# Low parts of the probabilities of head 1 on VectorE, of head 0 on GpSimd

## The chip, the cores and the metric

The kernel runs on all 8 cores of one Trainium2 chip. Each core has its own engines: TensorE multiplies matrices, VectorE, ScalarE and GpSimd work on elements, and SyncE issues the DMAs. The cores exchange nothing: each computes 256 of the 2048 output rows. The metric is the device time of the slowest core in microseconds (us), the median of several executions.

## The reference, cut to what matters

The computation is a graph transformer layer with 8 heads. `q`, `k` and `v` are reshaped, not transposed, into heads, so that a head is a block of rows. The adjacency is added twice, entries where it is zero are masked, and the result is a normalised residual.

```
n, d = x.shape                      # 2048, 256
h = Wq.shape[1] // d                # 8 heads
q = (x @ Wq).reshape(h, n, d)       # k and v likewise
a = jnp.einsum('hnd,hmd->hnm', q, k) * d ** -0.5 + adj + adj
a = jnp.where(adj == 0.0, -1000000.0, a)
a = jax.nn.softmax(a, axis=-1)
a = jnp.where(adj == 0.0, 0.0, a)
out = jnp.einsum('hnm,hmd->hnd', a, v).transpose(1, 0, 2).reshape(n, h * d)
x = layernorm(x + out @ Wout)
```

## The kernel before, in words

**High and low parts.** All products are made in float32 accuracy out of three products of split operands. An operand x is kept as a high part (x rounded to float32r by ScalarE) and a low part (x minus the high part), and a product is low times high, high times low and high times high (lines 588, 589 and 590). So nearly every operand costs one ScalarE instruction and one subtraction on VectorE or GpSimd.

**Tiling.** The heads are worked in four pairs (`PAIRS`), the 2048 key columns of a head in eight blocks, two blocks to a step: 4 steps to a pair (`GROUPS`), 16 steps `s` in all (`STEPS`). In step `s` a core makes four *groups* (`g`: query times weight block, 128 x 512 each), then four score tiles (`s`), each for 128 keys (`kt`) of one head of the pair (`h`), to which VectorE adds the adjacency (L844) and of which it keeps a running maximum (L851). Once a pair's maximum is known, the scores are shifted by it (`cut`, L883, VectorE), exponentiated (`exp`, L540, ScalarE), and split: the high part of a *probability* (`hi`, L548, ScalarE) and its low part (`lo`, L479 on GpSimd or L888 on VectorE), both into the tile `pt`. A step has four such chunks `c`: chunks 0 and 1 are head 0 of the pair, chunks 2 and 3 are head 1. Four *transfers* (`t`: probabilities times rows of x, two per head) and the weighing with Wv (`o`, into `ot_acc`) follow four steps after the scores. GpSimd also adds the exponentials into `running_sum` (`sum`, L467, 128 x 1024), splits loaded operands (L446) and prepares the masked argument (L493, L495).

**What sets the order.** Nothing is scheduled at run time. `schedule()` writes one list, `ITEMS`, by hand, and each engine walks the whole list and does the items that are its own, in that order. So an item that is made on another engine takes the place in that engine's queue which the list gives it. In the last three steps of a pair the low parts of the next step stand behind the scores of a step. The low parts of steps 4 and 8, the first steps of a pair, stand instead between the four groups of steps 8 and 12 (`halves(t, 0)` to `halves(t, 3)` in the branch `u == 0`).

**The ring.** Groups, scores, transfers and output parts all land in one ring of five PSUM banks (`RING`). TensorE may write the n-th of them when VectorE has finished with the (n - 5)-th: `pe.wait_ge(bank_free, BANK_NO[x] - RING + 1)`. VectorE gives a group's and a transfer's bank back with its low part (L822), a score's with the addition of the adjacency (L844), an output part's with the addition into `y` (L924). In step 8 the order in the ring is: two output parts, groups 1 to 4, two output parts, transfers 1 to 4, scores 1 to 4; so transfer 2 needs the bank of group 3, and transfer 3 that of group 4.

**Where the low parts are made.** `LOWS_ON` says it per step: VectorE in step 0 and in steps 12 to 15, GpSimd in steps 1 to 11. `wait_for_lo` counts the finished low parts on the engine that made them; TensorE waits for it before a transfer, VectorE before it writes the scores of four steps later into the same slot, and GpSimd before a sum in the steps whose low parts VectorE makes.

Of the kernel before, what the change touches and what calls it, by code (L numbers as in the profile page):

```python
# [20 lines left out]
KC = HIDDEN // P  # L21
# [3 lines left out]
PAIRS = HEADS // PAIR  # L25
GROUPS = BLOCKS // 2
STEPS = PAIRS * GROUPS
# [180 lines left out]
SUM_NO = {x: n for n, x in enumerate([x for x in ITEMS if x[0] in ("sum", "sumfold")])}  # L208
CHAINS = [x[1:] for x in ITEMS if x[0] == "top"]
DVE_SUM = ("sum", STEPS - 1, KC - 1)  # L210
LOWS_ON = ["dve" if s == 0 or s >= (PAIRS - 1) * GROUPS else "pool" for s in range(STEPS)]
SPLIT_NO = {n: k for k, n in enumerate([x[1] for x in ITEMS if x[0] == "split"])}
assert sorted(SPLIT_NO) == list(range(len(LOADS)))
assert len(set(ITEMS)) == len(ITEMS)
# [12 lines left out]
def build(nc, first, operands, x_res, adj, out):  # L227
# [3 lines left out]
    with ExitStack() as ctx:  # L231
# [3 lines left out]
        def sem(name):  # L235
            return ctx.enter_context(nc.semaphore(name))
# [68 lines left out]
        pt_ready = {"dve": sem("pt_ready_dve"), "pool": sem("pt_ready_pool")}  # L305
# [13 lines left out]
        def two(ap):  # L319
            return ap.rearrange("p (a b) -> p a b", a=2)  # L320
# [23 lines left out]
        def load_parts(n):  # L344
            kind, k = LOADS[n]
            if kind == "early":
                return [early_xt(part)[:, :, k % PAIR * ROWS:(k % PAIR + 1) * ROWS] for part in range(2)]
            if kind == "xt":
                return [xt[:, part, :, k % PAIR * ROWS:(k % PAIR + 1) * ROWS] for part in range(2)]
            if kind == "xr":  # L350
                return [xr[:, part, k % PAIR, :, :] for part in range(2)]
            if kind == "wq":
                return [wq_split[:, part, :, :] for part in range(2)]
            if kind == "wout":
                return [wout_of(k)[:, part, :, :] for part in range(2)]
            split = wk_split if kind == "wk" else wv_split
            return [split[:, part, :, k * HIDDEN:(k + 1) * HIDDEN] for part in range(2)]
# [4 lines left out]

        def wait_for_lo(eng, s, c):

            done = 4 * sum(LOWS_ON[m] == LOWS_ON[s] for m in range(s)) + c + 1
            eng.wait_ge(pt_ready[LOWS_ON[s]], done)

        def wout_of(h):

# [61 lines left out]
        @block.gpsimd  # L431
        def _(pool):
            nc.gpsimd.memset(ident[:, :], 0.0).then_inc(pool_step, 1)
            pool.wait_ge(pool_step, 1)
            nc.gpsimd.affine_select(out=ident[:, :], in_=ident[:, :], compare_op=ALU.not_equal, fill=1.0, base=0,
                                    pattern=[[-1, P]], channel_multiplier=1).then_inc(ident_ready, 1)
            nc.gpsimd.memset(ones[:, :], 1.0).then_inc(pool_step, 1)

            def lo_part(n):
                hi, lo = load_parts(n)  # L440
                if LOADS[n] == ("wv", 0):
                    pool.wait_ge(max_ready, 1)
                if LOADS[n] == ("wv", 1):
                    pool.wait_ge(top_ready, 1)
                pool.wait_ge(split_hi_ready, SPLIT_NO[n] + 1)
                nc.gpsimd.tensor_tensor(lo, two(raw_of(n)), hi.bitcast(F32), ALU.subtract  # L446
                                        ).then_inc(split_ready["pool"], 1)

            def add_mask(k):
                pool.wait_ge(mask_ready, k + 1)  # L450
                nc.gpsimd.tensor_tensor(bias[:, k, :], bias[:, k, :], masks[k % MASKS], ALU.add
                                        ).then_inc(bias_ready, 1)

            def sum_exponentials(x):
                s, kt = x[1:]
                p = s // GROUPS
                first = s % GROUPS == 0 and kt == 1
                if first and p:
                    pool.wait_ge(bank_full, BANK_NO["sums", p - 1] + 1)
                elif first:  # L460
                    pool.wait_ge(mask_counted, CHUNKS)
                else:
                    pool.wait_ge(pool_summed, SUM_NO[x])
                pool.wait_ge(exp_ready, 4 * (s + 1))
                if LOWS_ON[s] == "dve":
                    wait_for_lo(pool, min(s + 1, STEPS - 1) if s else s, 3)
                nc.gpsimd.tensor_tensor(running_sum[:, :, :, :], slots_of(s, 0) if first else running_sum[:, :, :, :],  # L467
                                        slots_of(s, kt), ALU.add).then_inc(pool_summed, 1)

            def fold_sums(x):  # L470
                pool.wait_ge(pool_summed, SUM_NO[x])
                nc.gpsimd.tensor_tensor(running_sum[:, :, 0, :], running_sum[:, :, 0, :], running_sum[:, :, 1, :],
                                        ALU.add).then_inc(pool_summed, 1)
                pool.wait_ge(pool_summed, SUM_NO[x] + 1)
                pool.sem_inc(sums_ready, 1)

            def lo_probability(s, c):
                pool.wait_ge(pt_hi_ready, s * 4 + c + 1)
                nc.gpsimd.tensor_tensor(pt[:, c, 1, :], scores[:, chunk_slot(s, c), :], pt[:, c, 0, :].bitcast(F32),  # L479
                                        ALU.subtract).then_inc(pt_ready["pool"], 1)  # L480

            def find_floor():
                pool.wait_ge(masked_ready, 1)
                nc.gpsimd.tensor_scalar(unmasked[:, :], masked[:, :], 0.0, None, ALU.is_equal).then_inc(pool_step, 1)
                pool.wait_ge(pool_step, 3)
                nc.gpsimd.tensor_scalar(floor[:, :], unmasked[:, :], NONE, MASKED / 2, ALU.mult, ALU.min
                                        ).then_inc(floor_ready, 1)

            def masked_argument(p):
                pool.wait_ge(top_ready, p + 1)  # L490
                if p:
                    pool.wait_ge(masked_exp_ready, p)
                nc.gpsimd.tensor_scalar(minus_top[:, :], top[:, :], -2.0, None, ALU.mult).then_inc(pool_step, 1)  # L493
                pool.wait_ge(pool_step, 4 + p)
                nc.gpsimd.tensor_scalar(masked_arg[:, :], minus_top[:, :], MASKED, 0.0, ALU.add, ALU.min  # L495
                                        ).then_inc(masked_arg_ready, 1)

            for x in ITEMS:
                if x[0] == "split" and splitter(x[1]) == "pool":
                    lo_part(x[1])  # L500
                elif x[0] == "mask":
                    add_mask(x[1])
                elif x[0] == "lo" and LOWS_ON[x[1]] == "pool":
                    lo_probability(*x[1:])
                elif x[0] == "sum" and x != DVE_SUM:
                    sum_exponentials(x)
                elif x[0] == "sumfold" and x[1] < PAIRS - 1:
                    fold_sums(x)
                elif x[0] == "floor":
                    find_floor()  # L510
                elif x[0] == "arg":
                    masked_argument(x[1])
# [289 lines left out]
        def _(dve):  # L802
# [131 lines left out]
            for x in ITEMS:  # L934
                if x[0] == "split" and splitter(x[1]) == "dve":
                    split_load(x[1])
                elif x[0] in SPLIT and ("rest", *x) not in ITEMS:
                    lo_part(x)
                elif x[0] == "rest":
                    lo_part(x[1:])  # L940
                elif x[0] == "mask":
                    make_mask(x[1])
                elif x[0] == "s":
                    bias_scores(x)
                elif x[0] == "peak":
                    peak(*x[1:])
                elif x[0] == "fold":
                    fold_max(x[2])
                elif x[0] == "top":
                    find_top(x)  # L950
                elif x[0] == "cut":
                    shift_scores(*x[1:])
                elif x[0] == "lo" and LOWS_ON[x[1]] == "dve":
                    lo_probability(*x[1:])
                elif x[0] == "sumfold" and x[1] == PAIRS - 1:
                    last_sums()
                elif x[0] == "sums":
                    sum_over_keys(x)
                elif x[0] == "denom":
                    invert_denominators(x[1])  # L960
                elif x[0] == "ot":
                    split_weighted(*x[1:])
                elif x[0] == "out":
                    add_output(x)
                    if x[1] == PAIRS - 1 and x[2] == 1:
                        variance(x)
# [40 lines left out]
```

## Time and profile before

| what | value |
|---|---|
| time, median of 3 runs (lowest) | 396.29 us (395.89) |
| the profiled execution: time, span of the slowest core | 396.16 us, 394.4 us |
| spans of the 8 cores | 392.5 to 394.4 us |
| TensorE busy | 385.5 us (98%) |
| VectorE busy | 270.1 us (68%) |
| ScalarE busy | 178.4 us (45%) |
| GpSimd busy | 196.0 us (50%) |
| GpSimd's low parts, L479 | 44, 70.3 us, 1629 ns each |
| GpSimd's sums, L467 | 23 + 4, 64.9 us, some 2400 ns each |

The third execution of the three took 432.83 us; it ran in a slower state of the chip and is left out of comparisons. The profile is one execution on the slowest core. A row of a timeline gives the start in us from the span's begin, the duration in us, the engine, the line, what is written from what, and in brackets the idle time of the engine before it and what ended that. The duration of an instruction is counted from when the engine has taken it up, so it holds the time in which the instruction itself waits for a port, and consecutive instructions of one engine overlap by some 0.1 us.

### The profile page before, as it was taken

What the parts mean: (1) busy time and instruction counts of PE and PEld (TensorE: products, weight loads), DVE (VectorE), ACT (ScalarE), POOL (GpSimd) and SP (SyncE); (2) the same over time, 40 slices, a digit from 0 to 9 for tenths busy, and PEclk for the clock granted to TensorE, in tenths of its full rate; (3) what the DMA queues carried; (4) which work ended last, traced back from release to release, by engine and by line L of the source; (5) the groups of instructions that cost most, each with busy time, mean ns of one, the idle gap of its engine ahead of it and who ended that gap; (6) DMA issues with size and microseconds to landing.
All of it is one profiled execution on the core that took longest, in us unless ns stands there. A gap on an engine that the chain in (4) does not pass through costs nothing.

```text
span 394.4 us, 4862 instructions; the slowest of 8 cores (392.5 to 394.4 us)
## 1 busy us (share of the span) xinstructions
PE 385.5 (98%) x1798; PEld 319.0 (81%) x1798; DVE 270.1 (68%) x397; ACT 178.4 (45%) x324; POOL 196.0 (50%) x133
## 2 busy tenths in 40 slices
PE   7999999999999999999999999999999999999994
PEld 6888877888888888888888888888888888878883
DVE  0787798956666587864857467786585648987546
ACT  2733317836173424734435233771615241775632
POOL 0494413693869621883654920579091842034350
PEclk9999999999999999999999999999999999999999
DMA  7932002110110121100000012010000001000000
GB/s 189 309 88 80 2 0 81 55 53 2 40 40 2 53 57 52 27 29 0 0 2 0 0 30 78 27 47 8 2 0 1 2 0 45 10 0 0 2 0 27
DMA packets 7638, 14.19 MB, mean 36 GB/s; under 512 B 832, under 2 KB 1344, under 8 KB 7616
## 3 DMA queue, kind: packets, MB, share of 16 engines
q1 hardware_dynamic: 7616, 13.90, 12.2%
q8 instruction: 14, 0.23, 0.3%
q14 instruction: 8, 0.07, 0.1%
HBM read 13.63 MB, written 0.26 MB: 35 GB/s over the span
## 4 chain that ended last, share of the span: by engine, by line
PE 92%; DVE 4%; DMA 2%; ACT 1%; issue 0%; POOL 0%; SPq 0%; DVEq 0%; ACTq 0%
PE ring L588 23%; PE ring L589 22%; PE ring L590 22%; PE ot_acc L588 7%; PE ot_acc L590 7%; PE ot_acc L589 7%; DMA scores<-first 2%; PE ring L760 1%; DVE running_max L851 1%; DVE y L924 1%; DVE scores L844 1%; PE ring L611 0%; DVE pt L888 0%; DVE tt L822 0%; PE shift_row L760 0%
## 5 line engine op out<-in xcount | busy, mean ns | idle before, releaser
L479 POOL TENSOR_TENSOR pt<-scores,pt 128x512 fp32r<-128x512 f32 x44 | 70.3, 1629 | 55.3 <-ACT pt L548 55.3
L822 DVE SCALAR_TENSOR_TENSOR tt<-ring,tt 128x512 fp32r<-128x512 f32 x72 | 49.6, 689 | 35.8 <-ACT tt L535 35.6
L822 DVE SCALAR_TENSOR_TENSOR gt<-ring,gt 128x512 fp32r<-128x512 f32 x56 | 38.3, 690 | 49.9 <-ACT gt L535 49.8
L535 ACT ACTIVATE gt<-ring 128x512 fp32r<-128x512 f32 x56 | 33.0, 595 | 83.7 <-PE ring L590 83.7
L535 ACT ACTIVATE tt<-ring 128x512 fp32r<-128x512 f32 x72 | 42.8, 598 | 60.9 <-PE ring L590 60.8
L467 POOL TENSOR_TENSOR running_sum<-running_sum,scores 128x1024 f32<-128x1024 f32 x23 | 55.2, 2398 | 11.9 <-DVE pt L888 10.9
L844 DVE TENSOR_TENSOR scores<-ring,bias 128x512 f32<-128x512 f32 x64 | 43.3, 689 | 14.1 <-PE ring L590 12.2
L588 PE MATMUL ot_acc<-tt,wv_split 128*128 128x512 f32 x128 | 50.4, 394 | 0.2 <-DVE tt L822 0.2
L588 PE MATMUL ring<-qt,wk_split 128*128 128x512 f32 (+1 forms) x128 | 49.9, 390 | 0.2 <-POOL wk_split L446 0.2
L588 PE MATMUL ring<-pt,xr 128*128 128x512 f32 x128 | 49.9, 390 | 0.0
L590 PE MATMUL ot_acc<-tt,wv_split 128*128 128x512 f32 x128 | 49.9, 390 | 0.0
L589 PE MATMUL ring<-pt,xr 128*128 128x512 f32 x128 | 49.8, 389 | 0.0
L589 PE MATMUL ot_acc<-tt,wv_split 128*128 128x512 f32 x128 | 49.8, 389 | 0.0
L590 PE MATMUL ring<-pt,xr 128*128 128x512 f32 x128 | 49.8, 389 | 0.0
L590 PE MATMUL ring<-qt,wk_split 128*128 128x512 f32 (+1 forms) x128 | 49.4, 386 | 0.0
L589 PE MATMUL ring<-qt,wk_split 128*128 128x512 f32 (+1 forms) x128 | 49.4, 386 | 0.0
L588 PE MATMUL ring<-gt,xt 128*128 128x512 f32 x112 | 43.9, 392 | 0.0
L590 PE MATMUL ring<-gt,xt 128*128 128x512 f32 x112 | 43.6, 389 | 0.0
L589 PE MATMUL ring<-gt,xt 128*128 128x512 f32 x112 | 43.6, 389 | 0.0
L540 ACT ACTIVATE scores<-scores 128x512 f32<-128x512 f32 x64 | 37.5, 625 | 11.4 <-DVE scores L883 11.1
L883 DVE TENSOR_TENSOR scores<-scores,shift_row 128x512 f32<-128x512 f32 x64 | 41.1, 679 | 1.9 <-PE shift_row L760 1.6
L851 DVE TENSOR_TENSOR running_max<-running_max,scores 128x1024 f32<-128x1024 f32 x24 | 40.2, 1673 | 0.8
(130 smaller groups left out, 623.0 us busy)
## 6 DMA issues: line engine op xcount, KB each, us to landing
raw<-operands SPq DMA_DIRECT2D x28, 256.0 KB, 2.7
scores<-operands SPq DMA_DIRECT2D x11, 256.0 KB, 8.1
bias<-adj SPq DMA_DIRECT2D x8, 256.0 KB, 8.9
scores<-first SPq DMA_DIRECT2D x2, 512.0 KB, 6.4
y<-x_res SPq DMA_DIRECT2D x1, 256.0 KB, 2.9
out<-y SPq DMA_DIRECT2D x2, 128.0 KB, 1.7
```

Source lines behind the costliest of these rows:

```text
L467: nc.gpsimd.tensor_tensor(running_sum[:, :, :, :], slots_of(s, 0) if first else running_sum[:, :, :, :], slots_of(s, kt), ALU.add).then_in ...
L479: nc.gpsimd.tensor_tensor(pt[:, c, 1, :], scores[:, chunk_slot(s, c), :], pt[:, c, 0, :].bitcast(F32), ALU.subtract).then_inc(pt_ready["po ...
L535: nc.scalar.activation(dst[0], src, ACT.Copy, scale=factor).then_inc(hi_ready, 1)
L540: nc.scalar.activation(scores[:, k, :], scores[:, k, :], ACT.Exp, scale=2.0).then_inc(exp_ready, 1)
L588: nc.tensor.matmul(dst, lhs(1), rhs(0), start=first, stop=False)
L589: nc.tensor.matmul(dst, lhs(0), rhs(1), start=False, stop=False)
L590: return nc.tensor.matmul(dst, lhs(0), rhs(0), start=False, stop=last)
L760: last = nc.tensor.transpose(dst[:, at:at + P], tile[:, h, 0, i * P:(i + 1) * P], ident[:, :])
L822: nc.vector.scalar_tensor_tensor(out=dst[1], in0=src, scalar=factor, in1=dst[0].bitcast(F32), op0=ALU.mult, op1=ALU.subtract).then_inc(ban ...
L844: nc.vector.tensor_tensor(scores[:, n, :], bank_of(x), bias[:, k, :], ALU.add).then_inc(bank_free, 1)
L851: settled(nc.vector.tensor_tensor(running_max[:, hs, :, :], slots_of(s, 0)[:, hs] if first else running_max[:, hs, :, :], slots_of(s, kt)[ ...
L883: nc.vector.tensor_tensor(two(scores[:, k, :]), two(scores[:, k, :]), row, ALU.subtract).then_inc(shifted, 1)
```

## The change

`LOWS_ON` now says the engine for each chunk of each step. In steps 1 to 11 the chunks 0 and 1 (head 0 of the pair) stay on GpSimd, and chunks 2 and 3 (head 1) are made by VectorE. Steps 0 and 12 to 15 are as before. `LOW_NO` numbers the low parts of each engine for `wait_for_lo`. The list `ITEMS` is the same.

```
-LOWS_ON = ["dve" if s == 0 or s >= (PAIRS - 1) * GROUPS else "pool" for s in range(STEPS)]
+LOWS_ON = [["dve" if s == 0 or s >= (PAIRS - 1) * GROUPS or c >= KC else "pool" for c in range(2 * KC)]
+           for s in range(STEPS)]
+LOW_NO = {(s, c): sum(LOWS_ON[m][k] == LOWS_ON[s][c] for m in range(s + 1) for k in range(2 * KC) if (m, k) <= (s, c))
+          for s in range(STEPS) for c in range(2 * KC)}
...
         def wait_for_lo(eng, s, c):
 
-            done = 4 * sum(LOWS_ON[m] == LOWS_ON[s] for m in range(s)) + c + 1
-            eng.wait_ge(pt_ready[LOWS_ON[s]], done)
+            eng.wait_ge(pt_ready[LOWS_ON[s][c]], LOW_NO[s, c])
...
-                if LOWS_ON[s] == "dve":
+                if LOWS_ON[s][0] == "dve":
                     wait_for_lo(pool, min(s + 1, STEPS - 1) if s else s, 3)
...
-                elif x[0] == "lo" and LOWS_ON[x[1]] == "pool":
+                elif x[0] == "lo" and LOWS_ON[x[1]][x[2]] == "pool":
                     lo_probability(*x[1:])
...
-                elif x[0] == "lo" and LOWS_ON[x[1]] == "dve":
+                elif x[0] == "lo" and LOWS_ON[x[1]][x[2]] == "dve":
                     lo_probability(*x[1:])
```

In the rows of the order, lines of the changed kernel are higher by 2 than those of the kernel before. This is VectorE's queue in step 8, from the low part of the first group (`gt`) to that of the first transfer (`tt`), before:

```order
L822 SCALAR_TENSOR_TENSOR gt<-ring,gt 128x512 [waits hi_ready]
L883 TENSOR_TENSOR scores<-scores,shift_row 128x512 [waits shift_full]
L822 SCALAR_TENSOR_TENSOR gt<-ring,gt 128x512 [waits hi_ready] x3
L924 SCALAR_TENSOR_TENSOR y<-ring,inv_denom,y 128x256 [waits bank_full,bank_free] x2
L822 SCALAR_TENSOR_TENSOR tt<-ring,tt 128x2x256 [waits hi_ready]
```

And the same place now:

```order
L824 SCALAR_TENSOR_TENSOR gt<-ring,gt 128x512 [waits hi_ready]
L885 TENSOR_TENSOR scores<-scores,shift_row 128x512 [waits shift_full]
L824 SCALAR_TENSOR_TENSOR gt<-ring,gt 128x512 [waits hi_ready]
L890 TENSOR_TENSOR pt<-scores,pt 128x512 [waits pt_hi_ready]
L824 SCALAR_TENSOR_TENSOR gt<-ring,gt 128x512 [waits hi_ready]
L890 TENSOR_TENSOR pt<-scores,pt 128x512 [waits pt_hi_ready]
L824 SCALAR_TENSOR_TENSOR gt<-ring,gt 128x512 [waits hi_ready]
L926 SCALAR_TENSOR_TENSOR y<-ring,inv_denom,y 128x256 [waits bank_full,bank_free] x2
L824 SCALAR_TENSOR_TENSOR tt<-ring,tt 128x2x256 [waits hi_ready]
```

The low part of chunk 2 now stands ahead of that of the third group, and the low part of chunk 3 ahead of that of the fourth. Each waits for ScalarE's high part of its chunk. Step 12 has the same rows.

This is GpSimd's queue at the same place and in the rest of step 8, before:

```order
L479 TENSOR_TENSOR pt<-scores,pt 128x512 [waits pt_hi_ready] x4
L467 TENSOR_TENSOR running_sum<-scores 128x1024 [waits exp_ready,bank_full]
L493 TENSOR_SCALAR minus_top<-top 128x4 [waits masked_exp_ready,top_ready]
L495 TENSOR_SCALAR masked_arg<-minus_top 128x4 [waits pool_step]
L446 TENSOR_TENSOR wout_split<-raw,wout_split 128x512 [waits split_hi_ready]
L479 TENSOR_TENSOR pt<-scores,pt 128x512 [waits pt_hi_ready] x4
L467 TENSOR_TENSOR running_sum<-running_sum,scores 128x1024 [waits exp_ready,pool_summed] x2
```

And now:

```order
L481 TENSOR_TENSOR pt<-scores,pt 128x512 [waits pt_hi_ready] x2
L469 TENSOR_TENSOR running_sum<-scores 128x1024 [waits exp_ready,bank_full]
L495 TENSOR_SCALAR minus_top<-top 128x4 [waits masked_exp_ready,top_ready]
L497 TENSOR_SCALAR masked_arg<-minus_top 128x4 [waits pool_step]
L448 TENSOR_TENSOR wout_split<-raw,wout_split 128x512 [waits split_hi_ready]
L481 TENSOR_TENSOR pt<-scores,pt 128x512 [waits pt_hi_ready] x2
L469 TENSOR_TENSOR running_sum<-running_sum,scores 128x1024 [waits exp_ready,pool_summed] x2
```

The sums follow directly on the low parts of chunk 1. They wait for the exponentials, and not for the low parts that VectorE makes.

This is VectorE's queue at the end of step 9, one of the nine steps of the other kind, before:

```order
L851 TENSOR_TENSOR running_max<-running_max,scores 128x1024 [waits bank_free]
L883 TENSOR_TENSOR scores<-scores,shift_row 128x512 [waits dve_step]
L883 TENSOR_TENSOR scores<-scores,shift_row 128x512 x3
L822 SCALAR_TENSOR_TENSOR gt<-ring,gt 128x512 [waits hi_ready] x4
L822 SCALAR_TENSOR_TENSOR tt<-ring,tt 128x2x256 [waits hi_ready] x4
```

And now:

```order
L853 TENSOR_TENSOR running_max<-running_max,scores 128x1024 [waits bank_free]
L890 TENSOR_TENSOR pt<-scores,pt 128x512 [waits pt_hi_ready,dve_step]
L890 TENSOR_TENSOR pt<-scores,pt 128x512 [waits pt_hi_ready]
L885 TENSOR_TENSOR scores<-scores,shift_row 128x512 x4
L824 SCALAR_TENSOR_TENSOR gt<-ring,gt 128x512 [waits hi_ready] x4
L824 SCALAR_TENSOR_TENSOR tt<-ring,tt 128x2x256 [waits hi_ready] x4
```

Both low parts stand between the running maximum and the four shifts.

## Rows read from the trace of the kernel before

**Rows 1.** The page's head, and busy us, share of the span, instructions.

```profile
span 394.4 us, 4862 instructions; the slowest of 8 cores (392.5 to 394.4 us)
PE 385.5 (98%) x1798; PEld 319.0 (81%) x1798; DVE 270.1 (68%) x397; ACT 178.4 (45%) x324; POOL 196.0 (50%) x133
```

**Rows 2.** Busy us by stretch: length, each engine, TensorE's granted clock, DMA share, GB/s.

```profile
core 4: us, PE busy (x) PEld busy (x) DVE busy (x) ACT busy (x) POOL busy (x), PEclk, DMA share, GB/s
...
60.00:152.00 92.00, 92.00 (x413) 75.72 (x412) 63.84 (x89) 44.84 (x83) 54.36 (x35) 1.00 0.16 46
152.00:176.00 24.00, 24.00 (x120) 20.37 (x119) 19.05 (x33) 14.49 (x28) 16.43 (x14) 1.00 0.09 24
176.00:246.00 70.00, 70.00 (x316) 57.92 (x315) 43.88 (x57) 26.83 (x48) 32.13 (x18) 1.00 0.05 15
246.00:270.00 24.00, 24.00 (x121) 20.37 (x119) 18.97 (x32) 15.08 (x29) 17.08 (x14) 1.00 0.13 34
270.00:337.00 67.00, 67.00 (x303) 55.46 (x301) 43.47 (x59) 24.81 (x45) 33.20 (x20) 1.00 0.03 8
```

**Rows 3.** TensorE's waits: who waited for whom, total us, times, longest.

```profile
PE ring L611 <- DMA scores<-first: 1.5, 2, 0.8
...
PE ot_acc L588 <- DVE tt L822: 0.2, 1, 0.2
```

**Rows 4.** Groups of low parts by line: count, busy us, mean ns, idle before.

```profile
L479 POOL TENSOR_TENSOR pt<-scores,pt 128x512 fp32r<-128x512 f32 x44 | 70.3, 1629 | 55.3 <-ACT pt L548 55.3
...
L888 DVE TENSOR_TENSOR pt<-scores,pt 128x512 fp32r<-128x512 f32 x20 | 12.8, 684 | 1.4 <-ACT pt L548 1.3
```

**Rows 5.** Timeline, GpSimd and VectorE: start us, us, engine, line, operation.

```profile
191.13 1.29 POOL L479 TENSOR_TENSOR pt<-scores,pt 128x512 fp32r<-128x512 f32 x1 [10.29 <-ACT pt L548]
...
191.41 2.10 DVE L851 TENSOR_TENSOR running_max<-running_max,scores 128x1024 f32<-128x1024 f32 x1
...
192.38 2.28 POOL L479 TENSOR_TENSOR pt<-scores,pt 128x512 fp32r<-128x512 f32 x1
...
235.42 1.23 DVE L851 TENSOR_TENSOR running_max<-running_max,scores 128x1024 f32<-128x1024 f32 x1
```

**Rows 6.** Timeline, ScalarE in step 8; the last row is of step 12.

```profile
159.51 0.63 ACT L548 ACTIVATE pt<-scores 128x512 fp32r<-128x512 f32 x1
160.03 0.59 ACT L535 ACTIVATE gt<-ring 128x512 fp32r<-128x512 f32 x1
160.51 0.64 ACT L548 ACTIVATE pt<-scores 128x512 fp32r<-128x512 f32 x1
...
253.59 0.62 ACT L548 ACTIVATE pt<-scores 128x512 fp32r<-128x512 f32 x1
```

**Rows 7.** Timeline, VectorE in step 8: low parts of the third and fourth group.

```profile
160.66 0.69 DVE L822 SCALAR_TENSOR_TENSOR gt<-ring,gt 128x512 fp32r<-128x512 f32 x1 [0.83 <-ACT gt L535]
161.67 0.69 DVE L822 SCALAR_TENSOR_TENSOR gt<-ring,gt 128x512 fp32r<-128x512 f32 x1 [0.32 <-ACT gt L535]
```

**Rows 8.** Timeline, GpSimd in step 8: low parts of chunks 0, 1, the sum.

```profile
157.91 2.55 POOL L479 TENSOR_TENSOR pt<-scores,pt 128x512 fp32r<-128x512 f32 x2
...
162.92 2.42 POOL L467 TENSOR_TENSOR running_sum<-scores 128x1024 f32<-128x1024 f32 x1
```

**Rows 9.** Timeline, TensorE in step 8: first products of the second and third transfer.

```profile
161.82 0.39 PE L588 MATMUL ring<-pt,xr 128*128 128x512 f32 x1
...
163.18 0.39 PE L588 MATMUL ring<-pt,xr 128*128 128x512 f32 x1
```

**Rows 10.** Timeline, end of step 12: running maximum, next group, TensorE's second transfer.

```profile
266.44 1.78 DVE L851 TENSOR_TENSOR running_max<-scores 128x1024 f32<-128x1024 f32 x1
...
273.05 0.69 DVE L822 SCALAR_TENSOR_TENSOR gt<-ring,gt 128x512 fp32r<-128x512 f32 x1 [2.31 <-ACT gt L535]
...
277.65 0.39 PE L588 MATMUL ring<-pt,xr 128*128 128x512 f32 x1
```

## The prediction

> **What bounds the kernel now.** I read the page's head and busy line first [rows 1], then the busy time by stretch [rows 2], then TensorE's own waits [rows 3]. The reader is to see that TensorE has nothing left to wait for: it is busy 98% of a 394.4 us span, and in the five stretches of rows 2, which together cover the time in which the change acts, its busy time equals the length of the stretch to the last digit (92.00 of 92.00, 24.00 of 24.00, and so on), with a granted clock of 1.00, which is 2.4 GHz. Its waits on other engines are 3.1 us in all (the two rows shown are the longest and the shortest); they lie in the start-up, before the first moved instruction. VectorE is busy 68% and GpSimd 50%. So work that moves between these two can gain nothing unless TensorE gets faster, and can only cost where it makes TensorE wait. The question is whether it does, and where.
>
> **What the change removes and adds.** Twenty-two of GpSimd's 44 low parts leave it: 22 x 1.63 us = 36 us off GpSimd [rows 4]. That is worth nothing on the path, since no row lets TensorE wait for GpSimd after start-up. Twenty-two are added to VectorE: 0.60 us each, from start to start, or 0.68 us to the end, where nothing disturbs them (mean 0.684 us of the 20 it already makes [rows 4]). That is 13 to 15 us more on an engine with some 124 us idle, about 72% busy. Costed by totals the change is zero. It is not settled by totals, for two reasons.
>
> First, the two engines hold each other up. [Rows 5]: a running maximum takes VectorE 1.23 us when GpSimd is idle (the row at 235.42). Issued at 191.41, while a GpSimd low part ran from 191.13 to 192.42, one took 2.10 us: it ended at 193.51, so it read from 192.28, 0.14 us before the GpSimd instruction ended. The next GpSimd low part, recorded from 192.38, took 2.28 us instead of 1.29: it waited for VectorE's maximum and ended 1.15 us after it. So the two take turns, whole instruction by whole instruction, when VectorE reads two operands from SBUF; a low part is such an instruction (scores and pt).
>
> Second, what now follows GpSimd's two low parts is a sum of exponentials, 1024 wide, 2.42 us [rows 8], where two more low parts stood. The trace shows no VectorE instruction with two SBUF operands against such a sum. The hold of a sum is therefore bounded by zero and by 2.42 us less 0.14; I take the whole, because the nearest rows [rows 5] show a hold to the end of the instruction, and a sum is the same operation on twice the columns. The Trainium skill, SBUF — State Buffer, section Who interferes with whom, says that GpSimd and VectorE take one shared pair of ports as an exclusive lock for the full instruction, and that issue order decides who blocks. By it the sum's hold is 2.42 us and the stall below is what I forecast; by a hold that is given up in the middle it would be about 0.1 us. The trace agrees for 512-wide instructions (the 2.10 us above) and does not show a 1024-wide one.
>
> **The place that decides: steps 8 and 12, in which the low parts of steps 4 and 8 are made between the four groups of a query pair.** There the low parts of chunks 2 and 3 enter VectorE's queue ahead of the low part of the third and of the fourth group (the order rows of the change). The third group's bank must be free before TensorE begins its second transfer, the fourth group's before its third, as the ring has five banks. Those two transfers begin at 161.82 and 163.18 [rows 9]; before, the low parts of these groups began at 160.66 and 161.67 [rows 7], ending at 161.35 and 162.36, so there are 0.47 and 0.82 us to spare.
>
> Now step by step, in times of the profile before:
> - GpSimd's two low parts end at 157.91 + 2.55 = 160.46 [rows 8], and let VectorE in at 160.32.
> - ScalarE's high part of chunk 2 ends at 159.51 + 0.63 = 160.14 [rows 6], so VectorE's low part of chunk 2 is asked for at about 160.2, waits 0.1 us, and ends at 161.0.
> - VectorE was in the queue first, so the sum, recorded from 160.42, waits for it and ends at 161.0 + 2.42 - 0.14 = 163.28.
> - The third group's low part reads PSUM and one SBUF operand. Its high part is ready at 160.62 [rows 6], so it goes from 160.93 to 161.62, in time for 161.82.
> - The high part of chunk 3 is ready at 161.15 [rows 6]. Its low part is asked for at 161.55 and held by the sum until 163.14; it ends at 163.82.
> - The fourth group's low part follows at 163.74 and ends at 164.43. TensorE wanted that bank at 163.18: it stalls **1.3 us** (1.25 and a little for the semaphore).
> What is queued behind on VectorE (two output additions, four transfers' low parts with four shifts between, four biased scores) comes about 2 us later than now, but TensorE and with it the transfers are also 1.3 us later, and every later bank is freed more than 0.5 us before its turn. So one stall, not a chain. Step 12 has the same instructions, the high part of chunk 2 at 253.59 against 159.51 [rows 6], so I count it twice: 2 x 1.3 = **2.6 us**. TensorE has no idle time in which to make that up.
>
> **The other nine steps** (the low parts of steps 1 to 3, 5 to 7 and 9 to 11) add two low parts after the last running maximum of a step, ahead of four shifts and the next groups' low parts. I walk the fullest, in step 12, through [rows 10]. The maximum ends at 266.44 + 1.78 = 268.22. The first sum ends 2.28 us later, 270.50; the low part of chunk 2 ends at 271.04, the second sum at 273.32, the low part of chunk 3 at 273.86. Four shifts at 0.60 us put the next group's first low part at 276.2 to 276.9 instead of 273.05, behind 2.31 us of idle time. TensorE wants that bank at 277.65: 0.75 us to spare. So I cost all nine at **nothing**; what hides them is the ring's five banks and VectorE's idle time ahead of the groups. If that cover were gone, each would cost the overrun beyond 0.75 us. GpSimd's earlier sums and splits hold nobody up.
>
> **Sum.** The profiled execution took 396.16 us, 1.8 us of it outside the span. 396.16 + 2.6 = **398.8 us**. It lies 0.13 us under the median shown, 396.29, which makes no difference here. A change of less than 2% is about what a measurement of this kernel cannot tell from none; 2.6 us is 0.7%.
>
> **The rivals.**
> - *No stall, so not slower (0.30).* If the sum lets VectorE in before its end, the low part of chunk 3 waits less. Without a wait it ends at 162.23, the fourth group's low part at 162.85, 0.33 us early. With a hold of half a sum it ends at 162.6 and the group at 163.2, a stall of 0.1 us. So the point is a wait of some 0.35 us. Time: 396.2 to 396.4. For it: no row shows the hold of a 1024-wide sum, and spans on GpSimd are rough. Against it: rows 5.
> - *The sum goes first (0.13).* VectorE's request for chunk 2 comes only 0.1 us before GpSimd is done. If the sum gets in ahead, that low part ends at 162.84 - 0.14 + 0.68 = 163.38, the third group's at 164.0, and TensorE stalls at the second transfer by 2.2 us; chunk 3 then follows undisturbed. 2 x 2.2 = 4.4: 400.6 us.
> - *The nine steps stall as well (0.05).* One more GpSimd instruction that gets ahead of VectorE there (1.3 to 2.4 us) uses up the 0.75 us in the fullest steps; 0.5 to 1.6 us in some two to four of them, with the 2.6 us: 400 to 405 us, over 2% only at the far end.
> - *Faster (0.02).* Only if TensorE's waits in rows 3 or its pace changed; rows 2 speak against it. At most a few tenths, 395.8 us.
>
> **The numbers.** My forecast has 0.50 and its own range is 398.2 to 399.4. The range that is to hold 8 in 10 takes in the case without a stall and the case where the sum goes first, since both are bounds of the one unknown price: 395.8 to 400.8. Faster by over 2% (under 388.4) 0.01; within 2% 0.97; slower by over 2% (over 404.2) 0.02, from the far end of the third rival.
>
> **What the profile after would show.** Right: VectorE's low parts with 0.68 us alone and up to 2.3 us when issued behind a GpSimd sum; in step 8 a TensorE wait of about 1.3 us at the first product of the third transfer, released by VectorE's low part of gt, and the same in step 12; TensorE's total waits up from 3.1 to about 5.7 us; GpSimd down to some 160 us busy. Wrong: low parts of chunk 3 in steps 8 and 12 of under 1.1 us, and TensorE busy throughout the stretch from 152 to 176 (the first rival); a wait at the second transfer instead of the third (the second); waits of TensorE at transfers in steps 5, 9 or 13 (the third rival).

## The result, and the profile after

The changed kernel takes **399.38 us** (median) against 396.13 us of the kernel before in the same comparison: ratio **1.0073**, 95% interval 1.0060 to 1.0086, so 2.4 to 3.4 us slower. The medians are over all ten executions, while the ratio compares means and leaves out one execution of the kernel before (432.83 us) and two of the changed one (418.59 and 418.68 us). The profiled execution took 398.65 us. Its core is 3, that of the profile before is core 4, and step 8 begins 0.7 us earlier in it, so below distances count, not absolute times.

The page's head and busy line of the changed kernel, to be read against [rows 1]:

```profile
span 396.9 us, 4868 instructions; the slowest of 8 cores (395.7 to 396.9 us)
...
PE 386.9 (97%) x1798; PEld 320.1 (81%) x1798; DVE 313.2 (79%) x419; ACT 179.1 (45%) x324; POOL 172.5 (43%) x111
```

Busy time by stretch, columns as in [rows 2]:

```profile
60.00:152.00 92.00, 92.00 (x416) 75.81 (x416) 73.21 (x95) 45.79 (x83) 47.92 (x28) 1.00 0.18 46
152.00:176.00 24.00, 22.87 (x111) 18.96 (x110) 20.82 (x32) 14.02 (x27) 14.12 (x10) 1.00 0.08 24
176.00:246.00 70.00, 70.00 (x315) 57.94 (x314) 58.34 (x66) 26.80 (x47) 25.74 (x13) 1.00 0.05 16
246.00:270.00 24.00, 22.88 (x114) 19.08 (x113) 20.16 (x32) 15.15 (x29) 13.33 (x11) 1.00 0.16 33
270.00:337.00 67.00, 67.00 (x303) 55.44 (x302) 57.08 (x65) 23.74 (x42) 27.91 (x15) 1.00 0.02 5
```

TensorE still fills three of the five stretches to the last digit. It lacks 1.13 us in the one with step 8 and 1.12 us in the one with step 12. Its waits, the counterpart of [rows 3], name the releaser, VectorE's low part of a group (`gt`); all eight cores have these two waits, and no others behind the start-up of over 0.2 us:

```profile
PE ring L590 <- DVE gt L824: 2.2, 2, 1.1
PE ring L767 <- DVE running_max L805: 1.0, 1, 1.0
PE ring L590 <- POOL wk_split L448: 0.2, 1, 0.2
```

Now step 8 itself. VectorE's timeline, to be read against [rows 7]: the low part of chunk 2, of the third group, of chunk 3, of the fourth group.

```profile
159.44 0.84 DVE L890 TENSOR_TENSOR pt<-scores,pt 128x512 fp32r<-128x512 f32 x1 [0.34 <-ACT pt L550]
160.20 0.68 DVE L824 SCALAR_TENSOR_TENSOR gt<-ring,gt 128x512 fp32r<-128x512 f32 x1
160.80 2.28 DVE L890 TENSOR_TENSOR pt<-scores,pt 128x512 fp32r<-128x512 f32 x1
163.01 0.68 DVE L824 SCALAR_TENSOR_TENSOR gt<-ring,gt 128x512 fp32r<-128x512 f32 x1
```

GpSimd's timeline at the same place, against [rows 8]:

```profile
157.17 2.56 POOL L481 TENSOR_TENSOR pt<-scores,pt 128x512 fp32r<-128x512 f32 x2
159.68 2.85 POOL L469 TENSOR_TENSOR running_sum<-scores 128x1024 f32<-128x1024 f32 x1
```

And TensorE's, against [rows 9]. A transfer is two products, and a product is three matrix multiplications (matmuls), of which the first is shown: the second product of the second transfer and the first product of the third, then the same two in step 12.

```profile
161.77 0.39 PE L590 MATMUL ring<-pt,xr 128*128 128x512 f32 x1
163.74 0.50 PE L590 MATMUL ring<-pt,xr 128*128 128x512 f32 x1 [1.13 <-DVE gt L824]
...
257.28 0.39 PE L590 MATMUL ring<-pt,xr 128*128 128x512 f32 x1
259.24 0.50 PE L590 MATMUL ring<-pt,xr 128*128 128x512 f32 x1 [1.12 <-DVE gt L824]
```

The reader is to see one story in three engines. The sum is recorded from 159.68 and lasts 2.85 us instead of 2.42, because it first waits for VectorE's chunk 2; it ends at 162.53. VectorE's chunk 3, taken up at 160.80, lasts 2.28 us instead of 0.68. The fourth group's low part stands behind it and ends at 163.69. TensorE, which makes such products 0.68 us apart, should have begun the third transfer at 162.45 and begins at 163.74, 1.29 us late. The first matmul behind the wait then lasts 0.50 instead of 0.39 us. So a stall costs 1.29 + 0.11 = 1.40 us, two of them 2.8 us, within the 2.4 to 3.4 us measured.

The groups of sums and low parts, against [rows 4]:

```profile
L469 POOL TENSOR_TENSOR running_sum<-running_sum,scores 128x1024 f32<-128x1024 f32 x23 | 62.0, 2697 | 11.9 <-DVE pt L890 10.9
L481 POOL TENSOR_TENSOR pt<-scores,pt 128x512 fp32r<-128x512 f32 x22 | 35.0, 1614 | 70.2 <-ACT pt L550 70.2
L890 DVE TENSOR_TENSOR pt<-scores,pt 128x512 fp32r<-128x512 f32 x42 | 54.9, 1344 | 2.4 <-ACT pt L550 2.0
```

VectorE's mean low part went from 0.684 to 1.344 us, and GpSimd's sums from 2.40 to 2.70 us: most of the collisions lie in the nine other steps, and those cost nothing. The end of step 12, against [rows 10], shows it (VectorE's maximum, two low parts, the next groups; TensorE's second transfer):

```profile
268.58 1.77 DVE L853 TENSOR_TENSOR running_max<-scores 128x1024 f32<-128x1024 f32 x1
270.38 5.56 DVE L890 TENSOR_TENSOR pt<-scores,pt 128x512 fp32r<-128x512 f32 x2
...
278.26 2.47 DVE L824 SCALAR_TENSOR_TENSOR gt<-ring,gt 128x512 fp32r<-128x512 f32 x4
...
279.79 0.39 PE L590 MATMUL ring<-pt,xr 128*128 128x512 f32 x1
```

Two low parts take 5.56 us there, behind two sums; the first group's bank comes free at 278.26 + 0.69 = 278.95, and TensorE wants it at 279.79. It is 0.84 us early.

### The profile page after: what moved, and what is told of

Read it like the earlier page. It is cut to its first block, busy times and chain, and to the rows that moved or that the text cites. A ratio compares the mean times of both kernels' runs of the same rounds, so it can differ in the third digit from the quotient of the medians.

```text
span 396.9 us, 4868 instructions; the slowest of 8 cores (395.7 to 396.9 us)
## 1 busy us (share of the span) xinstructions
PE 386.9 (97%) x1798; PEld 320.1 (81%) x1798; DVE 313.2 (79%) x419; ACT 179.1 (45%) x324; POOL 172.5 (43%) x111
## 4 chain that ended last, share of the span: by engine, by line
PE 90%; DVE 5%; ACT 3%; issue 2%; POOL 0%; DVEq 0%; ACTq 0%
PE ring L590 22%; PE ring L592 21%; PE ring L591 21%; PE ot_acc L590 7%; PE ot_acc L592 7%; PE ot_acc L591 7%; PE ring L767 1%; PE ring L613 1%; DVE pt L890 1%; PE ring L762 1%; ACT pt L550 1%; ACT gt L537 1%; DVE gt L824 1%; DVE running_max L853 1%; DVE y L926 1%
## 5 line engine op out<-in xcount | busy, mean ns | idle before, releaser
L469 POOL TENSOR_TENSOR running_sum<-running_sum,scores 128x1024 f32<-128x1024 f32 x23 | 62.0, 2697 | 11.9 <-DVE pt L890 10.9
L481 POOL TENSOR_TENSOR pt<-scores,pt 128x512 fp32r<-128x512 f32 x22 | 35.0, 1614 | 70.2 <-ACT pt L550 70.2
L890 DVE TENSOR_TENSOR pt<-scores,pt 128x512 fp32r<-128x512 f32 x42 | 54.9, 1344 | 2.4 <-ACT pt L550 2.0
L846 DVE TENSOR_TENSOR scores<-ring,bias 128x512 f32<-128x512 f32 x64 | 43.1, 689 | 13.2 <-PE ring L592 11.4
L824 DVE SCALAR_TENSOR_TENSOR gt<-ring,gt 128x512 fp32r<-128x512 f32 x56 | 37.0, 684 | 11.9 <-ACT gt L537 11.8
L853 DVE TENSOR_TENSOR running_max<-running_max,scores 128x1024 f32<-128x1024 f32 x24 | 44.6, 1858 | 0.8
```

Source lines behind the costliest of these rows:

```text
L824: nc.vector.scalar_tensor_tensor(out=dst[1], in0=src, scalar=factor, in1=dst[0].bitcast(F32), op0=ALU.mult, op1=ALU.subtract).then_inc(ban ...
L846: nc.vector.tensor_tensor(scores[:, n, :], bank_of(x), bias[:, k, :], ALU.add).then_inc(bank_free, 1)
L853: settled(nc.vector.tensor_tensor(running_max[:, hs, :, :], slots_of(s, 0)[:, hs] if first else running_max[:, hs, :, :], slots_of(s, kt)[ ...
L890: nc.vector.tensor_tensor(pt[:, c, 1, :], scores[:, chunk_slot(s, c), :], pt[:, c, 0, :].bitcast(F32), ALU.subtract).then_inc(pt_ready["dv ...
```

## The experiments

Theory: the whole loss is two stalls in steps 8 and 12, made by one GpSimd sum that holds VectorE's low part of chunk 3 until it ends, with the fourth group's low part queued behind. Rivals: the loss goes with the amount of work moved (A); it is the order in VectorE's queue and the wait for ScalarE, not GpSimd (B); TensorE waits for the low part itself (C); VectorE has time to spare in the nine steps whatever one adds (D).

These eight runs fell on two chips, 4 and 5 in the record (that of the first comparison is not named there). On them TensorE's granted clock is 0.81 instead of 1.00 through part of nearly every execution, of the kernel before too (its median there is 416.27 and 415.92 us). One such part lengthens a core's span by some 20 us. The ratios compare with the kernel before on the same chip. Where a kernel met the low clock more often than the kernel before did, its ratio says nothing of the stalls, and I compare spans of cores with about the same mean clock instead (0.92 stands for 0.915 to 0.935; ± is a 95% interval of the mean):

| kernel | core spans, clock 1.00: mean (number) | clock 0.92: mean (number) |
|---|---|---|
| before, chip 4 | 393.5 ± 0.2 us (42) | 413.98 ± 0.06 us (176) |
| the nine steps alone | 393.5 ± 0.3 (10) | 414.01 ± 0.08 (82) |
| steps 4 and 8 alone | none | 416.9 ± 0.7 (6) |
| the sum waits | 393.5 ± 0.2 (22) | 414.01 ± 0.09 (82) |
| the sum in halves | 393.9 ± 0.3 (16) | 414.26 ± 0.10 (80) |
| before, chip 5 | 393.5 ± 0.2 (26) | 413.73 ± 0.08 (78) |
| the changed kernel | 395.8 ± 0.8 (4) | 416.3 ± 0.5 (20) |
| steps 4 and 8 alone, again | 396.1 (2) | 416.8 ± 0.2 (16) |
| chunk 3 behind the group | 393.6 ± 0.3 (10) | 413.82 ± 0.11 (70) |

**The nine steps alone.** Where the low parts are shared:

```
-... or s >= (PAIRS - 1) * GROUPS or c >= KC else "pool" ...
+... or s >= (PAIRS - 1) * GROUPS or c >= KC and s % GROUPS else "pool" ...
```

> VectorE makes the low parts of chunks 2 and 3 in the nine steps 1-3, 5-7, 9-11 only; steps 4 and 8 stay on GpSimd as before. Theory (the whole loss sits in steps 8 and 12, where a sum of exponentials holds VectorE's low part of chunk 3 of steps 4 and 8): no loss, 396.1 us, ratio to the kernel before 0.999 to 1.001, no TensorE wait on VectorE after the start-up. Rival A (the 43 us more on VectorE, or the collisions in all eleven steps, cost in proportion): 9/11 of the loss, about 398.5 us, ratio 1.006.

Measured: ratio 0.9995 (0.9981 to 1.0008), and no wait of TensorE on `gt` in any core. In the profile of this run the first three of the nine steps lie in the stretch of low clock; for a clock of 1.00 throughout the ten core spans of the table speak, and the changed kernel itself, which has no such wait outside steps 8 and 12. Eighteen of the 22 moved instructions, and the collisions that go with them, cost nothing. Rival A falls.

**Steps 4 and 8 alone.** The complement:

```
-... or s >= (PAIRS - 1) * GROUPS or c >= KC else "pool" ...
+... or s >= (PAIRS - 1) * GROUPS or c >= KC and s % GROUPS == 0 else "pool" ...
```

> The complement: only the low parts of steps 4 and 8 (made in steps 8 and 12) are shared, the nine others stay on GpSimd. Theory: the whole loss, two TensorE waits of 1.4 us at the third transfer, 398.9 to 399.1 us, ratio 1.007. Rival A: 2/11 of the loss, 396.7 us, ratio 1.0013.

Measured: the ratio, 1.054, holds a second stretch of low clock and can't be compared. TensorE's waits of core 2 in the profile show the two stalls:

```profile
PE ring L590 <- DVE gt L824: 1.8, 2, 1.1
```

> The low parts of steps 4 and 8 alone, once more, as the first time every core run showed a lower clock. Theory: where the clock stays at 1.00, the whole loss of the change, a span of 396.4 us, ratio 1.007; rival A (loss in proportion to the number of moved instructions): 394.0 us, ratio 1.0013. Clock: as in the run of the changed kernel beside it.

Again 1.054 with the second stretch of low clock. At about equal clock the cores are 2.9 us (first time) and 3.0 us (second) longer than those of the kernel before, the second time 416.8 against 413.73 us. These spans mix two cases, as this run's profile shows. Cores 2 and 3 have the low clock at the start, as the kernels without stalls do, and both stalls; their spans are 417.0 and 416.1 us. Cores 6 and 7 (416.9 and 417.0 us) have it from behind the stall of step 8 on, and at 0.81 step 12 shows no wait. So the two waits of core 2 say more than the spans:

```profile
PE ring L590 <- DVE gt L824: 2.1, 2, 1.1
```

These are about the waits of the changed kernel (2.2 us), with 4 of the 22 instructions, where rival A expected a loss of 0.5 us in all.

**The changed kernel once more,** unedited:

> The changed kernel itself once more, beside the others. Theory: two TensorE waits at the third transfer, the span of a core whose clock stays at 1.00 is 2.9 us over that of the kernel before (396.4 against 393.5 us). In the profile of the kernel with the two steps alone the granted clock fell to 0.81 after the first wait and stayed there for some 160 us. If a wait of that size brings the fall with it, cores that show it here lie some 20 us higher still, and the kernels without a wait show no fall in mid-span; if the fall was chance, it is as frequent in the kernel before.

Measured: 436.6 to 439.14 us, in every execution with a stretch of low clock, so without a ratio. Its cores are 2.6 us longer at 0.92 (in the profile all six of these have one stall, not two) and 2.3 us at 1.00, with few cores and wide intervals. That does not contradict the 2.4 to 3.4 us of the first comparison, and adds little to it. The fall of the clock is told in the last section.

**The sum waits.** In steps 8 and 12 GpSimd's sum waits for VectorE's low part of chunk 3; all 22 moved instructions stay where they are:

```
                 if LOWS_ON[s][0] == "dve":
                     wait_for_lo(pool, min(s + 1, STEPS - 1) if s else s, 3)
+                elif s % GROUPS == 0:
+                    wait_for_lo(pool, s, 3)
```

> The whole change, but in steps 8 and 12 GpSimd's sum waits until VectorE has made the low part of chunk 3. All 22 instructions and their places stay. Theory (the sum's hold is the cause): that low part takes 0.68 us, the fourth group's bank is free in time, no TensorE wait, 396.1 to 396.4 us, ratio 1.000 to 1.001. Rival B (the cause is only that two instructions stand ahead of the groups' low parts and wait for ScalarE, no port): unchanged, 399 us, ratio 1.007.

Measured: ratio 1.0000 (0.9986 to 1.0015). VectorE's chunk 3 in step 8, GpSimd's sum, and the fourth group on core 4, whose clock is 1.00:

```profile
160.93 0.68 DVE L892 TENSOR_TENSOR pt<-scores,pt 128x512 fp32r<-128x512 f32 x1
161.53 0.68 DVE L826 SCALAR_TENSOR_TENSOR gt<-ring,gt 128x512 fp32r<-128x512 f32 x1
...
161.78 2.40 POOL L471 TENSOR_TENSOR running_sum<-scores 128x1024 f32<-128x1024 f32 x1 [1.92 <-DVE pt L892]
```

With the sum out of the way the low part takes 0.68 us, no core shows a wait on `gt`, and the loss is gone. Rival B, by which the place in the queue is enough, falls.

**The sum in halves.** The first sums of steps 4 and 8 as two instructions of 512 columns:

```
+                if s in (GROUPS, 2 * GROUPS):
+                    for h in range(PAIR):
+                        half = nc.gpsimd.tensor_tensor(running_sum[:, h, :, :], slots_of(s, 0)[:, h] if first else
+                                                       running_sum[:, h, :, :], slots_of(s, kt)[:, h], ALU.add)
+                    half.then_inc(pool_summed, 1)
+                    return
```

> The whole change, but GpSimd's first sums of the second and third pair (steps 4 and 8) are made as two instructions of 512 columns, one per head, in place of one of 1024. Theory with a hold to the end of an instruction: the low part of chunk 3 is held by the first half only, ends 1.1 us sooner, and the stall is 0.3 us instead of 1.4 in each of the two steps: 396.4 to 396.8 us, ratio 1.0005 to 1.002. If the hold belongs to GpSimd's stream of work and not to the instruction: unchanged, 399 us, ratio 1.007.

Measured: ratio 1.0005 (0.9992 to 1.0019), and 0.3 us (clock 0.92) to 0.4 us (clock 1.00) by core spans. VectorE's chunk 3, GpSimd's two halves, and TensorE's second product of the second transfer and first of the third, in step 8 on core 4, where the granted clock is 1.00 in this place:

```profile
160.21 1.18 DVE L896 TENSOR_TENSOR pt<-scores,pt 128x512 fp32r<-128x512 f32 x1
...
159.09 3.45 POOL L471 TENSOR_TENSOR running_sum<-scores 128x512 f32<-128x512 f32 x2
...
161.20 0.39 PE L596 MATMUL ring<-pt,xr 128*128 128x512 f32 x1
...
162.04 0.51 PE L596 MATMUL ring<-pt,xr 128*128 128x512 f32 x1
```

The low part takes 1.18 us: it waits for the first half and not for the second, which ends at 162.54, 1.15 us after it. That puts the hold at one instruction, and rules out that it belongs to GpSimd's stream of work. By the Trainium skill, SBUF — State Buffer, section Who interferes with whom, whichever of the two engines issues first has the shared ports for the whole instruction; the three runs agree, with a low part of 2.28 us behind a sum of 1024 columns, 1.18 behind one of 512 and 0.68 behind none. A small stall is left: the third transfer begins 0.84 us after the product before it instead of 0.68, and its first matmul lasts 0.51 us, so 0.16 + 0.12 = 0.28 us, near the 0.3 expected.

**Chunk 3 behind the group.** One place exchanged in the list:

```
-            items += [g[2]] + halves(t, 3) + [g[3]]
+            items += [g[2], ("hi", t, 3), g[3], ("lo", t, 3)]
```

> The whole change, with one place exchanged in the list: in steps 8 and 12 the low part of chunk 3 stands behind the low part of the fourth group, not ahead of it. The sum still holds it. Theory (the loss comes because the fourth group's low part is queued behind the waiting instruction): the group's bank is free at 162.4 of the profile before, ahead of its turn at 163.18; the low part of chunk 3 itself is needed only at the second half of the third transfer and comes just in time; no wait over 0.2 us, ratio 1.000 to 1.001. Rival C (TensorE's wait is for the low part of chunk 3 itself, not for the bank): the wait stays at over 1 us, ratio 1.006 or more.

Measured: ratio 1.0009 (0.9997 to 1.0020); by core spans 0.1 to 0.2 us, and no wait on `gt` in any core. In step 12 of core 6, at a clock of 1.00: VectorE's third and fourth group, then chunk 3; TensorE's second product of the second transfer, then the two products of the third, the second with the load of its weights (PEld):

```profile
274.71 1.43 DVE L824 SCALAR_TENSOR_TENSOR gt<-ring,gt 128x512 fp32r<-128x512 f32 x2
276.06 1.54 DVE L890 TENSOR_TENSOR pt<-scores,pt 128x512 fp32r<-128x512 f32 x1
...
276.30 0.39 PE L590 MATMUL ring<-pt,xr 128*128 128x512 f32 x1
...
276.98 0.39 PE L590 MATMUL ring<-pt,xr 128*128 128x512 f32 x1
...
277.65 0.19 PEld L590 LDWEIGHTS ring<-pt,xr 128*128 128x128 f32 x1 [0.25 <-DVE pt L890]
277.66 0.49 PE L590 MATMUL ring<-pt,xr 128*128 128x512 f32 x1
```

The sum still holds the low part, 1.54 us instead of 0.68, and it ends at 277.60. The third transfer begins at the usual 0.68 us after the product before it, 0.62 us ahead of that end. So the bank of the fourth group was what TensorE waited for, and rival C falls. The low part itself is needed by the second product of the third transfer and comes just in time: that product's weights wait 0.25 us for it, and its first matmul lasts 0.49 instead of 0.39 us. The same collision costs 1.4 us or 0.1 us, by what is queued behind it.

**Four low parts more in the nine steps.** Steps 4 and 8 as before the change; in the nine others VectorE makes the low part of chunk 3 five times, with the same values:

```
             def lo_probability(s, c):
                 dve.wait_ge(pt_hi_ready, s * 4 + c + 1)
+                if c == 3 and LOWS_ON[s][0] == "pool":
+                    for _ in range(4):
+                        settled(nc.vector.tensor_tensor(pt[:, c, 1, :], scores[:, chunk_slot(s, c), :],
+                                                        pt[:, c, 0, :].bitcast(F32), ALU.subtract))
```

> Only the nine other steps are shared, and in each VectorE makes the low part of chunk 3 four times more (same values, same place, each waited for), about 2.9 us more on VectorE in each. Theory (what hides the nine steps is the spare 0.8 to 1.3 us up to the second transfer in the fullest, steps 8, 9, 12 and 13, some 2 us in step 10): TensorE waits of about 2.1 us in steps 9, 12 and 13, 1.6 in step 8 and up to 0.8 in step 10, some 8 us in all, ratio 1.020 where the clock does not fall. Rival D (VectorE has time enough, 27 us more leave it at 82% busy): 396.1 us, ratio 1.000.

Measured: ratio 1.078, with a stretch of low clock in every core's span, and a mean clock under 0.90 in 30 of the 32. The least disturbed core, 6, has a mean clock of 0.928, and 1.00 from 180 us on; its span is 426.9 us, 13.2 more than the mean of the kernel before at about that clock (413.73), and its waits are

```profile
PE ring L590 <- DVE gt L824: 11.1, 7, 2.0
```

So the cover is real and finite: four more low parts in each step make TensorE wait for the next groups' banks, up to 2.0 us at a time, in seven steps where I had five. Rival D falls. In the five that I had named, the ends of steps 8, 9, 10, 12 and 13, the waits are 1.4, 2.0, 0.7, 1.9 and 2.0 us at a clock of 1.00, together the 8 us that I expected. The two others, at the ends of steps 4 and 5, are 1.1 and 2.0 us at a clock of 0.81. I had put the four low parts at 2.9 us everywhere; there they occupy VectorE for 7.1 and 8.0 us while GpSimd works on its sums and, in step 5, on a split.

## Why the prediction was right

The forecast was 398.8 us, 2.6 more than the execution it was made against; measured were 2.4 to 3.4 us more by ratio. The prediction says that a measurement of this kernel can hardly tell a change of under 2% from none; the interval of the ratio does tell 0.7% from none. By its own steps:

- *TensorE bounds, and nothing moved off GpSimd can gain.* Right: no variant came out clearly under the kernel before, and the nine steps alone came out at 0.9995.
- *The engines take turns by whole instructions, a 1024-wide sum too.* This was the unknown price, taken at its upper bound. Right: 2.28, 1.18 and 0.68 us for a whole sum, a half, none.
- *VectorE gets in ahead of the sum with chunk 2.* Right, and as close as put: its low part lasted 0.84 instead of 0.68 us, so it waited 0.16, and the sum ended 2.25 us after it, forecast 2.28. All eight cores show this order.
- *The third group's low part is not held.* Right: it lasts 0.68 us at 160.20, inside the time of the sum.
- *The stall at the third transfer.* The wait was put at 1.25 us and a little, 1.3 in all; it was 1.29, and 0.11 us came on top with the longer first matmul, which the prediction's sum left out. The term is 1.40 instead of 1.3, twice. One stall in each step and no chain behind it: right, the list has two waits.
- *TensorE's waits before lie in the start-up.* All but the shortest do. That one stands behind the last moved instruction, so nothing hangs on it; but it shows in the trace of before what the sum left out, as the first matmul behind it lasts 0.50 us:

```profile
346.69 0.50 PE L588 MATMUL ot_acc<-tt,wv_split 128*128 128x512 f32 x1 [0.20 <-DVE tt L822]
```

- *The nine steps cost nothing.* Right in step 12, where the first group was to be 0.75 us early and was 0.84. In the walk I took that step for the fullest; in this profile steps 9 and 13 have as little to spare.
- *What missed: the busy times.* I put VectorE at about 72% and GpSimd at some 160 us. They are 79% and 172.5 us, because the profile counts the time in which an instruction waits for the other engine as busy. I had priced 22 low parts at 0.60 to 0.68 us, 13 to 15 us, and VectorE's busy time rose by 43 us, 42 of them in the group of low parts. The term was mis-sized by a factor of three. It did no harm to the sum, as the holds that reach TensorE had a term of their own and the others lie beside TensorE's work.
- *TensorE's total waits.* Forecast a rise from 3.1 to about 5.7 us; the new waits are 2.2 us in the list, which counts each from the modelled end of the matmul before, so 1.1 where the spacing of the products gives 1.3.

The first rival (no stall) failed on the hold of the sum, the second (the sum goes first) on the order of arrival, 0.16 us apart; the third did not occur.

## What to carry to other kernels

Where VectorE and GpSimd both read two operands from SBUF, balance is not the measure: look at which long GpSimd instruction can stand in front of a VectorE instruction, and at what is queued behind that. A collision is harmless with spare time behind it. Where the next thing in the queue frees a buffer for the bound engine, it costs what the spare time does not cover: here 1.29 us of a hold of 2.28 - 0.68 = 1.60. Three edits take all or nearly all of the cost away without undoing the move: let the long instruction wait, cut it in two, or put the urgent work first. None of them makes this kernel faster than it was before, as the move itself gains nothing where TensorE bounds.

## What the runs showed that I had not expected

On the chips of the experiments a TensorE stall of about 1 us was often followed by a stretch of lower clock that costs far more than the stall. These are stretches of the changed kernel, run once more, on core 0 (columns as in [rows 2]; the third figure from the end is the granted clock):

```profile
150.00:170.00 20.00, 18.87 (x96) 15.74 (x96) 17.20 (x29) 12.82 (x26) 8.80 (x7) 1.00 0.04 14
170.00:180.00 10.00, 10.00 (x41) 8.29 (x40) 8.74 (x7) 2.10 (x5) 8.58 (x4) 0.85 0.08 29
180.00:270.00 90.00, 90.00 (x362) 75.44 (x361) 63.85 (x80) 34.38 (x62) 29.45 (x16) 0.81 0.06 15
...
340.00:400.00 60.00, 59.73 (x279) 49.28 (x278) 44.00 (x73) 32.57 (x60) 18.93 (x12) 1.00 0.03 9
```

TensorE stalls for 1.1 us between 150 and 170 us at a clock of 1.00; then the clock falls to 0.81, with TensorE busy without a gap, it is back at 1.00 by 340 us with TensorE just as busy, and this core's span is 417.2 us. 0.81 is neither of the two levels, 2.4 GHz (1.00) and 1.2 GHz (0.50). The Trainium skill, TensorE: Matmul & The Clock Gate, Part 1, tells of a peak-current limiter that takes a whole die to 13/16 of TensorE's clock when three of its cores run dense matmuls, and holds it while the load lasts; 13/16 is 0.8125 and agrees with 0.81. In the rest this case differs, and the measurement decides: the clock came back under the same load, and in this execution cores 0 and 1 fell at some 172 us, cores 2 and 3 of the same die at some 10 and again at some 287 us.

In the kernels with stalls, 126 of 176 core spans had a mean clock under 0.90, more than one such stretch of the usual length gives (steps 4 and 8 alone 42 of 48 and 22 of 40, the changed kernel 32 of 56, four more low parts 30 of 32); in the kernels without, the one before included, 26 of 728. The three profiles of steps 4 and 8 alone (both runs) and of the changed kernel once more say when. Their 24 cores have 32 stalls at a clock of 1.00. After 22 of these the clock fell, each time 8 to 10 us after TensorE went on, and nowhere else in mid-span; after 10 it did not, and cores 2 and 3 of the second run with steps 4 and 8 alone passed both stalls without a fall. Nor did it fall after the five stalls at 1.00 in core 6 of the last experiment. That the stall brings the fall, often but not always, is the likeliest reading, and not shown: falls without a wait on `gt` exist too, at some 10 us, behind the waits of the start-up, in most profiled cores of these chips, and at some 318 us in cores 4 and 5 of the sum in halves. In the first comparison 84 of the 88 core spans of the changed kernel stayed at 1.00. Why these runs differ from that one stays open. If the stalls do bring the falls, the price of the change is of another size on such a chip: the changed kernel once more has a median of 438.97 us against 415.92 us before, 5% instead of 0.7%, of which the stalls themselves are under 3 us.
